# The order of the small matmuls in the recurrent scores of a decoder layer

### What is the reference?

```python
att = rr @ kk * Wm           # per head; Wm is zero above the diagonal of time
y = att @ vv + rr @ state * wb
state = ws * state + kk * wkv @ vv
```

### What was edited?

The 24 matmuls of a task are issued in another order. The four row groups of a piece stay together; the pieces of the two halves (0 and 1) are mixed, and begin with late or across of half 0. Six orders are used in turn by the sequence's number. The same matmuls write the same places.

```diff
-                pieces = ((0, 0, 0, 3), (1, 1, 1, 3), (1, 0, 3, 4))
-                for mm in range(2):
+                wide, late, across = (0, 0, 0, 3), (1, 1, 1, 3), (1, 0, 3, 4)
+                order = (((0, late), (0, wide), (1, late), (0, across), (1, wide), (1, across)),
+                         ((0, late), (0, wide), (1, late), (1, wide), (0, across), (1, across)),
+                         ((0, late), (0, wide), (0, across), (1, late), (1, wide), (1, across)),
+                         ((0, across), (0, wide), (0, late), (1, late), (1, wide), (1, across)),
+                         ((0, across), (0, wide), (0, late), (1, wide), (1, late), (1, across)),
+                         ((0, across), (0, wide), (0, late), (1, wide), (1, across), (1, late)))[n % 6]
+                for mm, (side, keys, q0, q1) in order:
                     m = 2 * i + mm
-                    for side, keys, q0, q1 in pieces:
-                        for g in range(4):
...
+                    for g in range(4):
+                        rows32 = slice(32 * g, 32 * g + 32)
+                        at = (3 * mm + q0 % 3) * HALF
+                        done = e.matmul(rtb(g)[HALF * side:HALF * side + HALF, at:at + (q1 - q0) * HALF],
+                                        kT[rows32, m, HALF * keys:HALF * keys + HALF], rz[rows32, m, q0:q1, :],
+                                        start=True, stop=True)
```

More of the change, by code:

```diff
@@ L757, in scores_r @@
                     e.wait_ge(sem("act_Wv"), 1)
-                pieces = ((0, 0, 0, 3), (1, 1, 1, 3), (1, 0, 3, 4))
-                for mm in range(2):
-                    m = 2 * i + mm
-                    for side, keys, q0, q1 in pieces:
-                        for g in range(4):
[L763 to L767, removed]
+                wide, late, across = (0, 0, 0, 3), (1, 1, 1, 3), (1, 0, 3, 4)
[6 more added lines that the diff above has]
+                for mm, (side, keys, q0, q1) in order:
+                    m = 2 * i + mm
+                    for g in range(4):
[4 more added lines that the diff above has]
+                                        start=True, stop=True)
                 done.then_inc(sem(f"pe_Rs{i}"), 1)
```

### What did one profiled run look like?

One profiled execution on the slowest core, in us unless ns is written; L12 is line 12 of the kernel. 1 busy time (PEld: TensorE's weight loads), 2 busy tenths in 40 slices (PEclk: granted clock), 3 DMA queues, 4 the chain that ended last, 5 costly groups with the idle time before them and its releaser, 6 DMA issues.

```text
span 1297.9 us, 34513 instructions
## 1 busy us (share of the span) xinstructions
PE 1225.6 (94%) x13318; PEld 791.9 (61%) x13352; DVE 1096.3 (84%) x1912; ACT 813.4 (63%) x1580; POOL 643.9 (50%) x703
## 2 busy tenths in 40 slices
PE   5789999999999999999999999999999999999864
PEld 4566666566666666667666666666666666566421
DVE  7898988997888878888888988888898888878875
ACT  4566756566666666666667666666776665576541
POOL 7866355555455444544543454454446545454323
PEclk9999999999999999999999999999999999999987
DMA  8655132322223221222222113122212223312222
GB/s 293 164 151 149 37 78 61 68 53 61 65 69 73 73 65 35 61 73 62 65 73 72 36 49 86 54 73 73 73 42 55 53 62 73 85 48 44 70 53 61
DMA packets 137330, 97.08 MB, mean 75 GB/s; under 512 B 108112, under 2 KB 110160, under 8 KB 136400
## 3 DMA queue, kind: packets, MB, share of 16 engines
q1 hardware_dynamic: 137168, 94.87, 28.9%
HBM read 37.16 MB, written 8.39 MB: 35 GB/s over the span
## 4 chain that ended last, share of the span: by engine, by line
PE 81%; DVE 6%; issue 4%; DMA 3%; ACT 3%; SPq 1%; POOL 1%; POOLq 0%; ACTq 0%; DVEq 0%
PE bank_b L746 16%; PE bank_a L746 8%; PE bank_y L800 8%; PE bank_a L736 7%; PE bank_y L864 6%; PE rt L815 5%; PE rt L828 5%; PE rt L765 4%; PE bank_o L834 4%; PE bank_b L855 4%; PE bank_a L855 4%; PE bank_o L792 2%; PE bank_y L784 2%; PE bank_y L779 1%; PE bank_o L846 1%
## 5 line engine op out<-in xcount | busy, mean ns | idle before, releaser
L5012 POOL TENSOR_TENSOR gmem<-gmem,unit_g 128x1024 bf16<-128x1024 bf16 x64 | 126.3, 1974 | 242.9 <-DVE unit_g L2094 242.9
L2041 DVE TENSOR_REDUCE negm<-rt 128x16 f32<-128x2048 f32 x64 | 146.4, 2288 | 12.3 <-PE rt L815 11.6
L3735 ACT ACTIVATE pT<-rt 128x2048 f32<-128x2048 f32 x64 | 120.0, 1875 | 41.3 <-PE rt L828 24.9
L800 PE MATMUL bank_y<-w_Wo,yT 128*128 128x512 f32 x256 | 117.8, 604 | 5.3 <-issue 3.2
L864 PE MATMUL bank_y<-w2q,gmem 128*128 128x512 bf16 x478 | 113.0, 385 | 9.2 <-DMA gmem<-gmem 6.0
L746 PE MATMUL bank_a<-mix_r,w_Wr 128*128 128x128 f32 x1024 | 121.5, 277 | 0.1
L746 PEld LDWEIGHTS bank_b<-mix_k,w_Wk 128*128 128x128 f32 x1024 | 118.6, 193 | 4.4 <-issue 4.4
L746 PEld LDWEIGHTS bank_a<-mix_r,w_Wr 128*128 128x128 f32 x1024 | 117.2, 192 | 6.4 <-issue 5.3
L746 PE MATMUL bank_b<-mix_g,w_Wg 128*128 128x128 f32 x1024 | 120.1, 276 | 0.0
L746 PE MATMUL bank_b<-mix_k,w_Wk 128*128 128x128 f32 x1024 | 119.8, 275 | 0.0
L746 PEld LDWEIGHTS bank_b<-mix_g,w_Wg 128*128 128x128 f32 x1024 | 117.4, 192 | 2.2 <-issue 1.0
(11 more groups left out here) (262 smaller groups left out, 2831.5 us busy)
## 6 DMA issues: line engine op xcount, KB each, us to landing
qx<-qdense SPq DMA_DIRECT2D x64, 224.0 KB, 3.3
context<-ctx SPq DMA_DIRECT2D x32, 384.0 KB, 3.7
xin<-x SPq DMA_DIRECT2D x32, 256.0 KB, 3.5
gmem<-w SPq DMA_DIRECT2D x16, 512.0 KB, 4.6
out<-x SPq DMA_DIRECT2D x32, 256.0 KB, 2.4
vp<-vz SPq DMA_DIRECT2D x32, 128.0 KB, 3.5
odense<-oT SPq DMA_DIRECT2D x128, 32.0 KB, 2.0
pT<-Wv SPq DMA_DIRECT2D x1, 1024.0 KB, 8.9
```

What stands on the lines that cost most here:

```text
L800: done = e.matmul(bank_y[:, :], yT[:, c, :], wt["Wo"][:, c, :], start=(c == 0), stop=(c == KT - 1))
L2041: e.tensor_reduce(negm[:, 0:H].rearrange("p (g a j) -> p g j a", g=4, a=2)[:, :, 2 * i:2 * i + 2, :], rt[:, :].rearrange("p (g j a s) -> p ...
L3735: e.activation(pT[:, :, :].rearrange("p g n -> p (g n)"), rt[:, :], ACT.Exp, scale=float(D) ** -0.5).then_inc(sem(f"act_ex{i}"), 1)
L5012: e.tensor_tensor(blocks(half), blocks(half), per_block(unit[f"g{i}"], 32), ALU.mult).then_inc(sem(f"pool_gsc{i}"), 1)
```

### What were the times without the change?

| | |
|---|---|
| time, median of 3 runs (lowest to highest) | 1299.24 us (1298.41 to 1301.25) |
| profiled execution: time, span | 1299.69 us, 1297.9 us |
| TensorE busy (PE) | 1225.6 us, 94% |
| VectorE busy (DVE) | 1096.3 us, 84% |
| ScalarE busy (ACT) | 813.4 us, 63% |
| mean granted TensorE clock | 0.989 of full speed |

### What happened to the run time?

The edit hardly moved the run time (-0.34%).

The changed kernel took 1294.76 us, median of seven runs (1291.61 to 1297.33), against 1298.89 us for the kernel before, also seven runs (1297.93 to 1301.25). The ratio is 0.9966, 95% interval 0.9953 to 0.998: 4.4 us less, between 2.6 and 6.1. The profiled execution of after took 1297.33 us, the slowest of its seven, with a span of 1295.5 us.

The account below looks back on a forecast made before the run. TensorE was taken to bound the kernel, through the length of its scores tasks: 74 ns a task, 4.7 us over 64 tasks, of which 81%, 3.8 us, is kept, giving 1295.4 us, range 1291.0 to 1301.5.

Parts of the forecast that it names:

- TensorE sets the pace: At the recurrent-scores tasks: TensorE bounds the kernel, busy 94% of the span, with 81% of the chain of waits.
- only the length of the task counts: Recurrent-scores tasks: an earlier end gains little, since VectorE waited for these matmuls only six times, 2.6 us in all.
- passes start in order in each row group: Scores task: with each pass waiting for its own side, 1088 column passes in the old order, mean 1003 in the new.
- 74 ns a task: Recurrent-scores tasks: 85 column passes saved by the new orders, 74 ns each task, 4.7 us over 64 tasks.
- TensorE's share of the chain, 81%: Whole kernel: 81% of the 4.7 us, so 3.8 us, is kept; the rest goes into waits for other engines.
- the sides would overlap only when wide comes first: Scores task: pieces now put first run alone, 111 ns a task more, kernel ends at 1306 us; slower had 0.15.
- the weight loads set the pace: Scores task: 48 weight loads in 1.00 us set the pace, nothing changes; within 0.2% had 0.29.

### Why was the prediction partly right?

**What made the kernel faster.** A recurrent-scores task takes 924 ns on average instead of 1074 ns, because the last seven of its 24 matmuls no longer wait, or wait less, beside free tiles (a tile is one row group on one side) for the first ones to end. With wide or late pieces at the head the 18th matmul starts 34 or 35 ns after the end of the first: a wide one ends at 536 ns, a late one at 428 ns. An across one ends at 323 ns and holds nothing back. With six further orders in turn, the lengths of a task worked out from that rule (869, 1070, 985, 883, 964, 1070 ns) were met by 866, 1073, 985, 881, 971 and 1076 ns. (Those lengths contain one fixed remainder of 45 ns, set by the old order and the six of the change.) The 64 tasks save 9.6 us, and the kernel 4.4 us by the ratio 0.9966 (2.6 to 6.1).

**The bound.** The prediction said that TensorE sets the pace, and that only the length of the task counts and not the moment at which VectorE gets its scores. That held: VectorE waited for these matmuls 2.6 us before and 2.1 us after. With the loops turned so that all pieces of one row group came before those of the next, the tasks grew by 59.1 us and the kernel by about 53.

**The size of the saving per task missed by half.** The prediction assumed that passes start in order in each row group and that each waits only for its side, and worked out 74 ns a task; 150 ns were measured. The rule itself fell, not only a number in it. For the order across, late, wide, wide, late, across it asks for 1185 ns, and that order took 866 ns, the shortest of all thirteen piece orders. The trace has the second pass of late starting at 187 ns and the second pass of wide, which comes earlier in the program, at 215 ns. In place of the rule the runs show a limit of entry: about 17 matmuls in program order, counted from the oldest unfinished one. A second limit, one matmul that has not begun on each tile, is read from the one run with the row groups one after the other, where a task took 2002 ns; it fits that run and was not tested further.

The Trainium skill, in "TensorE: Matmul & The Clock Gate", Part 3, "The mechanism", names a reorder window 64 deep, through which weight loads are pulled ahead of matmuls in flight, and says that matmuls start and end strictly in program order. If every record takes a place in it, with four records to a matmul of 4-byte numbers (two weight loads, two passes), an estimate from that figure is 16 matmuls in the window; this case's traces agree nearly, with 17 starting before a stall. By the second no pass could overtake another; the pass starts at 187 and 215 ns say otherwise, and so does a third wide matmul that started at 396 ns while the second across matmul, ahead of it in the program, started at 611 ns with the row groups one after the other. There the measurement decides.

**The share that reaches the end missed the other way.** The prediction took TensorE's share of the chain, 81%, as the share of a saving that is kept. The measured one is 4.4 of 9.6 us, 0.46, and 0.27 to 0.64 by the interval. With the order across, wide, late, late, wide, across (881 ns) in every sequence 8.7 of 11.9 us arrived, 5.1 of 7.1 when only the middle eighteen sequences had it, 1.7 of 5.5 when only the seven at either end had it; the intervals of these three are 0.54 to 0.93, 0.46 to 0.99 and below 0 to 0.64. A share of the chain is an average over the span; near the ends the chain runs through other engines. Here it is after, from 1236 us on (start us, us, what):

```profile
1236.75 0.28 ACT negT L3732
1237.04 1.05 DMA qx<-negT
1238.11 1.28 ACT L4935
1239.39 1.80 issue
1241.19 1.89 ACT pT L3740
...
1251.62 0.55 SPq L260
...
1254.10 3.05 DMA odense<-oT
...
1267.74 2.41 DMA hqT<-hz
...
1273.97 3.07 DMA gmem<-gmem
...
1282.69 0.44 DVE gmem L2141
```

The last sequence walks from engine to engine. In the two profiled executions the tasks save 9.7 us and the spans differ by 2.4 us, and three quarters of what is missing went in five pieces. Ahead of the first output projection, near 58 us, TensorE's idle time was 3.72 us instead of 3.15, and the call took 6.56 us instead of 5.37 at a lower mean clock. Near 786 us TensorE waited 1.73 us for a transfer, where it had waited 0.40 us. In the last sequence a store took 3.05 us, as in the rows above, where it had taken 1.96 us. TensorE's last call took 6.51 us instead of 5.21, again at a lower clock. Together that is 5.5 us. From 250 to 950 us, where TensorE is busy 99% of the time, 3.8 of 5.5 us were kept. Two of the waits are in these rows of after (waited for: us in total, times, longest us):

```profile
PE bank_o L851 <- DMA odense<-oT: 2.6, 1, 2.6
...
PE rt L820 <- DMA context<-ctx: 1.7, 1, 1.7
```

Before, the first of these waits was 1.6 us. How much of this is caused by the earlier arrival and how much is chance of one execution stays open. The clock is a rival that no run excludes: the seven runs of the changed kernel had a mean granted clock of 0.983 to 0.989, on average 0.9863, and fourteen later runs of the kernel before 0.987 to 0.989, on average 0.9882. A difference of 0.0019 over 1294 us is at most 2.5 us, an estimate from these numbers, and that is half of the 5.2 us that did not arrive. A run of the kernel before at 0.992 took 1295.82 us, where two beside it at 0.988 and 0.987 took 1301.7 and 1302.12 us.

That the forecast of 1295.4 us lay 0.6 us from the measured 1294.76 us is luck, because a saving half as large as the real one was multiplied by a share nearly twice as large: 74 ns × 64 × 0.81 is 3.8 us, 150 ns × 64 × 0.46 is 4.4 us.

**The two rivals.** That the sides would overlap only when wide comes first, which gave 111 ns more a task and 1306 us, fell: with late or across first both sides run from the start, and no order that began so took more than 1076 ns, against 1074 ns before. That the weight loads set the pace, so that nothing changes, fell too: the same 48 loads are there in tasks of 881 and of 1074 ns.

### What carries over to other kernels?

Where small matmuls share TensorE's array, write down which tile each uses and in what order they enter: a busy tile or a long matmul at the head of the program holds back matmuls for tiles that are free. Go round the tiles, with a short piece at the head, the long ones soon behind it and a short one last: orders of that kind took 866 to 958 ns here, and a short head with a long piece last took 1076 ns. Do not take the chain's average share for the share of a saving that arrives: it was 0.81 here and 0.46 arrived. Before a missing microsecond is put down to other engines, compare the granted clock of the same calls before and after.

### What did the hardware show that was not expected?

- Fourteen orders of the same 24 matmuls took from 866 to 2002 ns.
- A limit on what TensorE holds ahead: 17 matmuls of 4-byte numbers counted from the oldest unfinished one, with the 18th starting 34 or 35 ns after that one's end. Each of these matmuls has two weight loads and two passes, so the runs do not say which of them is counted.
- A second limit, read from one run: one matmul that has not begun on each tile, with the next entry 6 ns after it begins (390 and 396 ns).
- Once entry was held back by the first limit the four row groups followed each other 16 to 17 ns apart (571, 588, 605), and not 6 to 7 as at the start of a task.
- The granted clock fell in one kernel and not in another at the same call, after nearly the same waits: after 1.41 and 2.03 us of idle the call took 5.89 us, mostly at the lower level, and after 1.41 and 2.02 us it took 3.67 us at the full clock. The first output projection took 3.67, 5.37 or 6.56 us in different kernels.
